# Spacing the gathers: two additions per gather in the first part, and a wait for a product before every second gather in the later parts

## The chip, the cores and the metric

One core of a Trainium2 chip runs the kernel. The metric is the device time in microseconds. A profile is one further execution, recorded by the hardware profiler. Five engines work beside each other and meet only at semaphores: TensorE (PE in the rows; PEld its weight loads), VectorE (DVE), ScalarE (ACT), GpSimd (POOL) and SyncE (SP), which only starts transfers here.

## The reference

For 2048 rows, 32 embedding tables are looked up (`e[b, f] = tbl_f[ids[b, f]]`, 64 numbers each). From the 32 vectors of a row come 32 sums, and for each of the 496 pairs i < j the number `e_i^T K_ij e_j`, with a 64 x 64 matrix of its own for each pair. These 528 numbers and 16 dense features go through a small network, all in float32:

```python
outer = jnp.einsum('bpd,pde,bpe->bp', xi, kernels, xj)
z = jnp.concatenate([jnp.sum(x, axis=-1), outer], axis=1)
h = jnp.concatenate([z, dense_ctx], axis=1)
h = jnp.maximum(h @ W_top1 + b_top1, 0.0)
h = jnp.maximum(h @ W_top2 + b_top2, 0.0)
y = h @ W_top3
```

## The kernel before

**Parts, stages, gathers.** The 2048 rows are done in 8 parts (`q`) of 256 rows, which are two tiles of 128 rows. A stage is a pair of tables; a part has 16 stages. For each stage four indirect DMAs (two tiles x two tables) fetch 128 rows of 64 numbers each into the tile `gathered`, so a part has 64 gathers and the kernel 512, numbered k = 0 to 511 in the order of POOL's program (L322). `gathered` holds the 16 stages of one part: a gather of the next part writes over the stage of the part before.

**Steps and products.** Each part has 64 steps, 512 in all. In a step TensorE multiplies transposed embeddings with the matrices of some pairs into a PSUM buffer (three of them, `m_ps`), and VectorE multiplies the result with the other embeddings of the pairs: this is the product of the step, which counts `prod_ready` up by one. 32 steps of a part are "even" (product at L490 from `x_t`; their sums over the 64 numbers are taken by TensorE with the matrix `sel`, L676) and 32 are "turned" (product at L515, straight from `gathered`; their sums are taken by ScalarE, 16 activations for each of 20 steps, L424, or by VectorE, one reduction for each of 12, L523). The order of the steps is written out by hand (`TURNED_FIRST` for part 0, `TURNED_LATER` for the others). Steps 0 to 3 of part 0 need stages up to 3, the turned steps of the columns 1, 2 and 3 need stages 4 to 7, 8 to 11 and 12 to 15: they begin in part 0 with steps 4, 20 and 36, in the later parts with steps 1, 18 and 32.

**From a gather to a step.** TensorE transposes a stage (two stages at a time from part 1 on; L568), ScalarE copies it to `x_t` (L368). The transposes of a later part lie between its steps and the last steps of the part before: stages 0 to 5 before its first step, 6 and 7 behind step 2, 8 and 9 behind step 8, 10 and 11 behind step 20, 12 and 13 behind step 31, 14 and 15 behind step 43. The small network of a part runs in the gaps of the next one.

**POOL's program.** Four gathers are in flight. Before gather k, POOL waits for the landing of gather k - 4 (`halve`, L292). From part 1 on, POOL also adds the two halves of the gathered 64 numbers (one addition of 32 for each gather, `x_halved`) and of each two gathers the quarters (`fold`, L302, `x_folded`), and VectorE reduces the 16 that are left to the sum of x (L474). In part 0 POOL adds nothing: there VectorE takes the sums from `gathered` (L465), and VectorE, TensorE and the turned products wait for the landings themselves. Before the first gather of a stage in a later part, POOL waits until the stage's old content has been read: its transpose, its half or sum, and the last turned product that reads its column (`LAST_TURNED`):

```python
if a // COLS in LAST_TURNED[q - 1]:
    pool.wait_ge(prod_ready, (q - 1) * NS + LAST_TURNED[q - 1][a // COLS] + 1)
```

These three columns come free behind steps 16, 30 and 61 of the part before, so POOL issues its gathers in bursts with pauses between them.

SP's queue loads the matrices (`k_sb`, L343) in ten pieces, the later ones behind ScalarE's first copies to `x_t`, then the weights of the network.

Of the kernel before, what the change touches and what calls it, by code (L numbers as in the profile page):

```python
# [5 lines left out]
B, F, D = 2048, 32, 64  # L6
DENSE, H1, H2 = 16, 512, 256
P = 128
NQ = 8
QB = B // NQ  # L10
TILES = QB // P
STAGES = F // 2
GATHERS = 2 * TILES
GR = STAGES
XR = 2 * STAGES
IN_FLIGHT = 4
# [2 lines left out]
BD = 1  # L19
MR = 3  # L20
COLS = 4


def pair_index(i, j):
# [24 lines left out]
for _a in range(STAGES):  # L49
    for _m in range(_a):  # L50
        if (_a // COLS, _m) not in TURNED:
            _rest.append((_a, _a, _m, _m))
        if len(_rest) == 2:
            EVEN.append(sorted(_rest, key=lambda e: e[2]))
            _rest = []
    if _a % COLS == COLS - 1:
        EVEN.append([(_b - 1, _b, _b - 1, _b) for _b in (_a - 2, _a)])
# [28 lines left out]
for _what, _i in STEPS[0]:  # L86
# [3 lines left out]
    elif _i % TILES == 0:  # L90
        K_AT[_what, _i // TILES] = _n
        _n += COLS
NK = _n
# [9 lines left out]
NB = NG // GROUPS_OF_BLOCK  # L103
TURNED_OF_BLOCK = P // (4 * COLS)
ZB = len(TURNED) // TURNED_OF_BLOCK
# [54 lines left out]
SUM_BEHIND = (3, 3, 4, 4)  # L160
PIECE = 4 * COLS // len(SUM_BEHIND)
KEEPS = {}
# [22 lines left out]
def dlrm_tower(nc, ids, tables, kmat, dense_t, w1, b1, w2, b2, w3, out):  # L185
    fp32, i32 = mybir.dt.float32, mybir.dt.int32
    ALU = mybir.AluOpType
    ACT = mybir.ActivationFunctionType
    AX = mybir.AxisListType

    ctx = ExitStack()
    with ctx:
# [6 lines left out]
        def sem(name):  # L199
            return ctx.enter_context(nc.semaphore(name))  # L200
# [3 lines left out]
        gathered = sb("gathered", [P, TILES, GR, 2 * D])  # L204
        x_half = sb("x_half", [P, TILES, 2, D // 2])
        x_fold = sb("x_fold", [P, GR, TILES, 2, D // 4])
        prod = sb("prod", [P, PR, 2, 2 * QB])
        turned_act = sb("turned_act", [P, BA, 2, COLS * P])
        turned_dve = sb("turned_dve", [P, BD, 2, COLS * P])
        z_turned = sb("z_turned", [P, 2, TILES, ZB * P])  # L210
        z_sb = sb("z_sb", [P, 2, NZ, QB])
        z_nat = sb("z_nat", [P, 2, TILES, SUM_ROWS])
# [25 lines left out]
        gather_landed = [sem(f"gather_landed{r}") for r in range(IN_FLIGHT)]  # L238
# [3 lines left out]
        prod_ready = sem("prod_ready")  # L242
        reduced = sem("reduced")
        x_halved = sem("x_halved")
        x_folded = sem("x_folded")
        x_summed = sem("x_summed")
# [9 lines left out]
        y_stored = sem("y_stored")  # L256

        LAST = NQ - 1
        FIRST_K = STAGES * GATHERS

        def place(what, q, n):

# [11 lines left out]
        @block.gpsimd  # L274
        def _(pool):
            nc.gpsimd.memset(ident[:], 0.0).then_inc(zeroed, 1)
            pool.wait_ge(zeroed, 1)
            nc.gpsimd.affine_select(out=ident[:], in_=ident[:], compare_op=ALU.not_equal, fill=1.0,
                                    base=0, pattern=[[-1, P]], channel_multiplier=1).then_inc(consts_ready, 1)
            pool.wait_ge(idx_loaded, 16)  # L280


            def halve(k):
                G, n = divmod(k, GATHERS)
                t, f = divmod(n, 2)
                at = gathered[:, t, G % GR, f * D:(f + 1) * D]
                pool.wait_ge(gather_landed[k % IN_FLIGHT], (k // IN_FLIGHT + 1) * 16)
                if k < FIRST_K:
                    return
                if k >= FIRST_K + GATHERS:  # L290
                    pool.wait_ge(x_folded, (k - GATHERS - FIRST_K) // 2 + 1)
                nc.gpsimd.tensor_tensor(x_half[:, t, f, :], at[:, 0:D // 2], at[:, D // 2:D], ALU.add).then_inc(x_halved, 1)  # L292

            def fold(j):

                G, t = divmod(j, TILES)
                if 2 * j < FIRST_K:
                    return
                pool.wait_ge(x_halved, 2 * j + 2 - FIRST_K)
                if t == 0:  # L300
                    pool.wait_ge(x_summed, G - GR + 1)
                nc.gpsimd.tensor_tensor(x_fold[:, G % GR, t, :, :], x_half[:, t, :, 0:D // 4],  # L302
                                        x_half[:, t, :, D // 4:D // 2], ALU.add).then_inc(x_folded, 1)

            for k in range(NQ * STAGES * GATHERS):
                G, n = divmod(k, GATHERS)
                q, a = divmod(G, STAGES)
                t, f = divmod(n, 2)
                if k >= IN_FLIGHT:
                    halve(k - IN_FLIGHT)  # L310
                if k > IN_FLIGHT and (k - IN_FLIGHT) % 2 == 0:
                    fold((k - IN_FLIGHT) // 2 - 1)
                if n == 0 and G >= GR:
                    pool.wait_ge(tr_filled, place_of_stage(q - 1, a))
                    if q == 1:
                        pool.wait_ge(x_summed, G - GR + 1)
                    else:
                        pool.wait_ge(x_halved, (G - GR + 1) * GATHERS - FIRST_K)
                    if a // COLS in LAST_TURNED[q - 1]:

                        pool.wait_ge(prod_ready, (q - 1) * NS + LAST_TURNED[q - 1][a // COLS] + 1)
                nc.gpsimd.indirect_dma_start(  # L322
                    out=gathered[:, t, G % GR, f * D:(f + 1) * D], out_offset=None, in_=tables[2 * (STAGES - 1 - a) + f],
                    in_offset=bass.IndirectOffsetOnAxis(ap=idx[:, k:k + 1], axis=0),
                ).then_inc(gather_landed[k % IN_FLIGHT], 16)
            for k in range(NQ * STAGES * GATHERS - IN_FLIGHT, NQ * STAGES * GATHERS, 2):
                fold(k // 2 - 1)
                halve(k)
                halve(k + 1)
            fold(NQ * STAGES * TILES - 1)  # L330

        @block.sync
        def _(sp):
# [119 lines left out]
        def _(dve):  # L453
# [5 lines left out]

            def sum_x(q, a, n):  # L460
                G = q * STAGES + a
                if q == 0:
                    for landed in gather_landed:
                        dve.wait_ge(landed, (G + n) * GATHERS // IN_FLIGHT * 16)
                    nc.vector.tensor_reduce(z_nat[:, 0, :, 2 * a:2 * a + 2],  # L465
                                            gathered[:, :, G % GR, :].rearrange("p t (f n) -> p t f n", n=D),
                                            axis=AX.X, op=ALU.add).then_inc(x_summed, 1)
                    return
                dve.wait_ge(x_folded, (G + n - STAGES) * TILES)
                if q >= 2 and a == 0:  # L470

                    dve.wait_ge(tr_filled, place("xsum", q - 2, 0))
                at = G % GR
                nc.vector.tensor_reduce(z_nat[:, q % 2, :, 2 * a:2 * a + 2 * n].rearrange("p t (s f) -> p s t f", f=2),  # L474
                                        x_fold[:, at:at + n, :, :, :], axis=AX.X, op=ALU.add).then_inc(x_summed, n)
# [18 lines left out]
            def turned_product(q, i):  # L494
                c, t = divmod(i, TILES)
                p, first = q * NS + STEP_OF[q]["turned", i], COLS * TURNED[c][0]
                if t == 0 and q == 0:
                    for landed in gather_landed:
                        dve.wait_ge(landed, (first + COLS) * GATHERS // IN_FLIGHT * 16)
                elif t == 0:  # L500
                    dve.wait_ge(x_halved, (q * STAGES + first + COLS) * GATHERS - FIRST_K)
                dve.wait_ge(step_done, p + 1)
                if BY_VECTOR[i]:
                    r = q * NTD + RANK[i]
                    to = turned_dve[:, r % BD, :, :]
                    if r >= BD:
                        dve.wait_ge(summed_dve, r - BD + 1)
                else:
                    r = q * NTA + RANK[i]
                    to = turned_act[:, r % BA, :, :]  # L510
                    if r >= BA:
                        dve.wait_ge(summed_act, len(SUM_BEHIND) * (r - BA + 1))
                at = (q * STAGES + first) % GR
                other = gathered[:, t, at:at + COLS, :].rearrange("p c n -> p (c n)").unsqueeze(1).to_broadcast([P, 2, COLS * P])
                nc.vector.tensor_tensor(to, m_ps[:, p % MR, :, :], other, ALU.mult).then_inc(prod_ready, 1)  # L515
# [34 lines left out]
        def _(pe):  # L550
# [6 lines left out]

            def transpose(q, a):
                G, n = q * STAGES + a, STAGES_AT_ONCE[q]
                if q == 0:  # L560
                    for landed in gather_landed:
                        pe.wait_ge(landed, (G + n) * GATHERS // IN_FLIGHT * 16)
                else:
                    pe.wait_ge(x_halved, (G + n) * GATHERS - FIRST_K)
                free_tr("x", q, a)
                for c in range(n):
                    for t in range(TILES):
                        last = nc.tensor.transpose(tr[:, c, t * P:(t + 1) * P], gathered[:, t, (G + c) % GR, :], ident[:])  # L568
                last.then_inc(tr_filled, 1)
# [222 lines left out]
```

## Time and profile before

| | us |
|---|---|
| median of 3 runs | 1181.68 (1181.34 to 1192.89) |
| the profiled execution | 1184.09 |
| its span, first to last instruction | 1182.3 |
| TensorE busy in it | 911.7 |
| VectorE busy | 725.8 |
| ScalarE busy | 712.7 |
| POOL busy | 652.6 |
| mean granted clock of TensorE | 0.893 of full speed |

The profiled execution is 2.4 us over the median, and its span leaves 1.8 us of it outside the first and the last instruction. Busy time is added up over stretches of different kind, so a share of it doesn't say what an engine waits for in one of them; the windows below do, each a stretch from one time to another, counted from the start of the span. "Issue" and "remote" as the cause of a wait mean that the profile shows no event that ended it.

### The profile page before, as it was taken

The page shows a single profiled execution, that of the slowest core. Times are in us where ns is not written, and L with a number is a line of the kernel's source. Part 1 is how long each engine was busy: PE and PEld are TensorE (multiplying, and loading weights), DVE is VectorE, ACT ScalarE, POOL GpSimd, SP SyncE. Part 2 cuts the span into 40 slices and gives each one's busy share as a digit, 9 for nine tenths or more (in the row PEclk, how much of TensorE's full clock was granted, in tenths as well). Part 3 has the DMA queues.
Part 4 walks back from the last instruction along what each step waited for, and adds up shares of the span by engine and source line. Part 5 has one row for each costly group of instructions (what it writes and reads, how often), then busy time and mean ns, then how long its engine had stood idle before and what let it go on. Part 6 is the DMA issues. An engine that isn't in the chain of part 4 may idle for free.

```text
span 1182.3 us, 20855 instructions
## 1 busy us (share of the span) xinstructions
PE 911.7 (77%) x5904; PEld 487.6 (41%) x5904; DVE 725.8 (61%) x684; ACT 712.7 (60%) x5282; POOL 652.6 (55%) x1190
## 2 busy tenths in 40 slices
PE   1413877967898688967889778986789777898998
PEld 0201433434453344534445345542445434454565
DVE  0201777844695566845667466864559555687994
ACT  0011767656773577735776467745677457775995
POOL 6775454488708766287643886177770885615000
PEclk9755898977899799998889898997889978899999
DMA  4411300001001000011000110000000110000000
GB/s 140 129 26 35 127 16 13 12 22 22 19 2 22 19 19 16 7 22 19 17 12 11 23 21 18 6 17 20 19 19 2 21 22 16 17 7 15 1 2 1
DMA packets 19972, 28.78 MB, mean 24 GB/s; under 512 B 8968, under 2 KB 9616, under 8 KB 18960
## 3 DMA queue, kind: packets, MB, share of 16 engines
q0 software_dynamic: 16384, 16.81, 7.0%
q1 hardware_dynamic: 3472, 10.63, 2.6%
q8 instruction: 48, 0.79, 0.3%
q14 instruction: 68, 0.56, 0.1%
HBM read 27.40 MB, written 0.01 MB: 23 GB/s over the span
## 4 chain that ended last, share of the span: by engine, by line
PE 52%; another core or an unknown queue 15%; issue 15%; DVE 10%; ACT 4%; DMA 2%; POOL 1%; DVEq 0%
PE m_ps L646 16%; PE m_ps L662 15%; PE acc L676 10%; PE tr L587 5%; DVE prod L490 4%; ACT turned_act L424 3%; DVE turned_act L515 3%; PE tr L601 2%; PE tr L568 2%; DMA gathered<-in_tbl,idx 2%; DVE turned_dve L515 1%; DVE z_turned L523 1%; POOL gathered L322 1%; PE m_ps L648 1%
## 5 line engine op out<-in xcount | busy, mean ns | idle before, releaser
L322 POOL DMA_INDIRECT gathered<-in_tbl,idx x512 | 489.4, 956 | 416.5 <-DVE turned_act L515 252.0
L424 ACT ACTIVATE turned_act<-turned_act 128x64 f32<-128x64 f32 x2560 | 613.8, 243 | 45.1 <-DVE turned_act L515 21.4
L424 ACT ACTIVATION_READ_ACCUMULATOR turned_act<-turned_act 128x1 f32 x2560 | 485.2, 190 | 20.3 <-issue 17.7
L490 DVE TENSOR_TENSOR prod<-m_ps,x_t 128x1024 f32<-128x1024 f32 x256 | 311.4, 1219 | 213.5 <-remote 131.0
L646 PE MATMUL m_ps<-x_t,k_sb 64*128 64x256 f32 x1024 | 310.9, 430 | 151.2 <-issue 90.4
L662 PE MATMUL m_ps<-k_sb,x_t 64*128 64x512 f32 x1024 | 288.3, 642 | 57.1 <-DVE turned_dve L515 23.4
L646 PEld LDWEIGHTS m_ps<-x_t,k_sb 64*128 64x128 f32 x1024 | 197.0, 206 | 297.0 <-issue 192.5
L648 PE MATMUL m_ps<-x_t,k_sb 64*128 64x256 f32 x1024 | 313.7, 431 | 0.7 <-issue 0.7
L515 DVE TENSOR_TENSOR turned_act<-m_ps,gathered 128x1024 f32<-128x1024 f32 x160 | 193.1, 1218 | 116.8 <-remote 82.9
L648 PEld LDWEIGHTS m_ps<-x_t,k_sb 64*128 64x128 f32 x1024 | 196.5, 206 | 2.4 <-issue 2.1
L676 PE MATMUL acc<-prod,sel 128*32 128x256 f32 x2048 | 180.4, 439 | 9.7 <-issue 4.5
L515 DVE TENSOR_TENSOR turned_dve<-m_ps,gathered 128x1024 f32<-128x1024 f32 x96 | 117.3, 1222 | 77.0 <-remote 62.9
L662 PEld LDWEIGHTS m_ps<-k_sb,x_t 64*128 64x128 f32 x1024 | 97.7, 196 | 156.4 <-issue 109.2
L368 ACT ACTIVATE x_t<-tr 128x512 f32<-128x512 f32 (+1 forms) x72 | 39.3, 545 | 188.2 <-remote 112.6
L292 POOL TENSOR_TENSOR x_half<-gathered 128x32 f32<-128x32 f32 x448 | 117.1, 261 | 9.7 <-remote 1.2
L523 DVE TENSOR_REDUCE z_turned<-turned_dve 128x16 f32<-128x1024 f32 x96 | 116.0, 1209 | 0.0
L676 PEld LDWEIGHTS acc<-prod,sel 128*32 128x32 f32 x2048 | 63.0, 120 | 106.4 <-issue 73.5
L587 PE MATMUL tr<-z_sb,w_sb 128*128 128x256 f32 x280 | 73.7, 413 | 8.4 <-ACT x_t L368 5.4
L568 PE MATMUL tr<-ident,gathered 128*128 128x128 f32 x256 | 48.0, 297 | 38.0 <-DMA gathered<-in_tbl,idx 34.3
L587 PEld LDWEIGHTS tr<-z_sb,w_sb 128*128 128x128 f32 x280 | 55.2, 206 | 34.5 <-issue 18.6
L302 POOL TENSOR_TENSOR x_fold<-x_half 128x32 f32<-128x32 f32 x224 | 57.1, 255 | 3.4 <-remote 3.2
L568 PEld LDWEIGHTS tr<-ident,gathered 128*128 128x128 f32 x256 | 27.7, 144 | 69.0 <-issue 58.1
(37 smaller groups left out, 159.9 us busy)
## 6 DMA issues: line engine op xcount, KB each, us to landing
gathered<-in_tbl,idx POOLq DMA_INDIRECT x512
k_sb<-in_kmat SPq DMA_DIRECT2D x7, 1024.0 KB, 5.6
w_sb<-in_w SPq DMA_DIRECT2D x1, 1280.0 KB
k_sb<-in_kmat SPq DMA_DIRECT2D x2, 256.0 KB, 3.3
k_sb<-in_kmat SPq DMA_DIRECT2D x1, 512.0 KB
w_sb<-in_w SPq DMA_DIRECT2D x1, 512.0 KB
idx<-in_ids SPq DMA_DIRECT2D x1, 256.0 KB, 2.8
z_sb<-in_dense_t SPq DMA_DIRECT2D x8, 16.0 KB
```

Of the source, the lines that this page charges most:

```text
L292: nc.gpsimd.tensor_tensor(x_half[:, t, f, :], at[:, 0:D // 2], at[:, D // 2:D], ALU.add).then_inc(x_halved, 1)
L322: nc.gpsimd.indirect_dma_start(out=gathered[:, t, G % GR, f * D:(f + 1) * D], out_offset=None, in_=tables[2 * (STAGES - 1 - a) + f], in_of ...
L424: last = nc.scalar.activation(row, row, ACT.Copy, accum_out=z_turned[:, q % 2, t, 16 * c + n:16 * c + n + 1])
L490: nc.vector.tensor_tensor(prod[:, r % PR, :, :].rearrange("p u (e n) -> p u e n", e=2), m_ps[:, p % MR, :, :].rearrange("p u (e n) -> p u ...
L515: nc.vector.tensor_tensor(to, m_ps[:, p % MR, :, :], other, ALU.mult).then_inc(prod_ready, 1)
L523: nc.vector.tensor_reduce(z_turned[:, q % 2, t, 16 * c:16 * c + 16], turned_dve[:, (q * NTD + RANK[i]) % BD, :, :].rearrange("p f (u n) -> ...
L568: last = nc.tensor.transpose(tr[:, c, t * P:(t + 1) * P], gathered[:, t, (G + c) % GR, :], ident[:])
L587: last = nc.tensor.matmul(to, w1_sb[:, b, n * P:(n + 1) * P], z_sb[:, q % 2, b, :], start=(begin and b == blocks[0]), stop=(end and b == b ...
L646: nc.tensor.matmul(m_ps[:, p % MR, 0, n * QB:(n + 1) * QB], k_sb[0:D, at + n, :], x_t[0:D, slot(q, a0), :], start=True, stop=True)
L648: last = nc.tensor.matmul(m_ps[:, p % MR, 1, n * QB:(n + 1) * QB], k_sb[D:P, at + n, :], x_t[D:P, slot(q, a1), :], start=True, stop=True)
L662: last = nc.tensor.matmul(m_ps[:, p % MR, f, :], x_t[f * D:(f + 1) * D, slot(q, m), t * P:(t + 1) * P], k_sb[f * D:(f + 1) * D, at:at + CO ...
L676: last = nc.tensor.matmul(acc[c * 32:c * 32 + 32, 0:QB], sel[:, 30 - 2 * row:62 - 2 * row], prod[:, (q * NE + e) % PR, u, n * QB:(n + 1) * ...
```

## The change

In part 0, POOL now makes a half and a fold of its own for each gather (two additions per gather) right behind the landing; in the later parts it folds two gathers at once, as before. Transposes, sums of x and turned products of part 0 wait for these as they do in the later parts, and VectorE's sums from `gathered` are gone. From gather 64 on, each even k waits until product k - 40 is done. The old waits for free buffers stay, with the same meaning.

```diff
+LEAD = 40
...
             def halve(k):
...
                 pool.wait_ge(gather_landed[k % IN_FLIGHT], (k // IN_FLIGHT + 1) * 16)
-                if k < FIRST_K:
-                    return
-                if k >= FIRST_K + GATHERS:
-                    pool.wait_ge(x_folded, (k - GATHERS - FIRST_K) // 2 + 1)
+                if k >= GATHERS:
+                    pool.wait_ge(x_folded, k - GATHERS + 1)
                 nc.gpsimd.tensor_tensor(x_half[:, t, f, :], at[:, 0:D // 2], at[:, D // 2:D], ALU.add).then_inc(x_halved, 1)
...
+            def fold(k):
+                G, n = divmod(k, GATHERS)
+                t, f = divmod(n, 2)
+                pool.wait_ge(x_halved, k + 1)
+                if n == 0 and G >= GR:
+                    pool.wait_ge(x_summed, G - GR + 1)
+                nc.gpsimd.tensor_tensor(x_fold[:, G % GR, t, f, :], x_half[:, t, f, 0:D // 4],
+                                        x_half[:, t, f, D // 4:D // 2], ALU.add).then_inc(x_folded, 1)
+
+            def fold_two(k):
+                G, n = divmod(k, GATHERS)
+                pool.wait_ge(x_halved, k + 2)
+                if n == 0 and G >= GR:
+                    pool.wait_ge(x_summed, G - GR + 1)
+                nc.gpsimd.tensor_tensor(x_fold[:, G % GR, n // 2, :, :], x_half[:, n // 2, :, 0:D // 4],
+                                        x_half[:, n // 2, :, D // 4:D // 2], ALU.add).then_inc(x_folded, 2)
...
                 if k >= IN_FLIGHT:
                     halve(k - IN_FLIGHT)
-                if k > IN_FLIGHT and (k - IN_FLIGHT) % 2 == 0:
-                    fold((k - IN_FLIGHT) // 2 - 1)
+                if IN_FLIGHT < k <= STAGES * GATHERS + IN_FLIGHT:
+                    fold(k - IN_FLIGHT - 1)
+                elif k > IN_FLIGHT and k % 2 == 0:
+                    fold_two(k - IN_FLIGHT - 2)
                 if n == 0 and G >= GR:
                     pool.wait_ge(tr_filled, place_of_stage(q - 1, a))
-                    if q == 1:
-                        pool.wait_ge(x_summed, G - GR + 1)
-                    else:
-                        pool.wait_ge(x_halved, (G - GR + 1) * GATHERS - FIRST_K)
+                    pool.wait_ge(x_halved, (G - GR + 1) * GATHERS)
                     if a // COLS in LAST_TURNED[q - 1]:
 
                         pool.wait_ge(prod_ready, (q - 1) * NS + LAST_TURNED[q - 1][a // COLS] + 1)
+                if n % 2 == 0 and k >= STAGES * GATHERS:
+                    pool.wait_ge(prod_ready, k - LEAD)
                 nc.gpsimd.indirect_dma_start(
...
             def sum_x(q, a, n):
                 G = q * STAGES + a
-                if q == 0:
-                    for landed in gather_landed:
-                        dve.wait_ge(landed, (G + n) * GATHERS // IN_FLIGHT * 16)
-                    nc.vector.tensor_reduce(z_nat[:, 0, :, 2 * a:2 * a + 2],
-                                            gathered[:, :, G % GR, :].rearrange("p t (f n) -> p t f n", n=D),
-                                            axis=AX.X, op=ALU.add).then_inc(x_summed, 1)
-                    return
-                dve.wait_ge(x_folded, (G + n - STAGES) * TILES)
+                dve.wait_ge(x_folded, (G + n) * GATHERS)
...
             def turned_product(q, i):
...
-                if t == 0 and q == 0:
-                    for landed in gather_landed:
-                        dve.wait_ge(landed, (first + COLS) * GATHERS // IN_FLIGHT * 16)
-                elif t == 0:
-                    dve.wait_ge(x_halved, (q * STAGES + first + COLS) * GATHERS - FIRST_K)
+                if t == 0:
+                    dve.wait_ge(x_halved, (q * STAGES + first + COLS) * GATHERS)
...
             def transpose(q, a):
                 G, n = q * STAGES + a, STAGES_AT_ONCE[q]
-                if q == 0:
-                    for landed in gather_landed:
-                        pe.wait_ge(landed, (G + n) * GATHERS // IN_FLIGHT * 16)
-                else:
-                    pe.wait_ge(x_halved, (G + n) * GATHERS - FIRST_K)
+                pe.wait_ge(x_halved, (G + n) * GATHERS)
```

## Rows read from the trace of the kernel before

**Rows 1.** Span and busy time of each engine, from the page.

```profile
span 1182.3 us, 20855 instructions
...
PE 911.7 (77%) x5904; PEld 487.6 (41%) x5904; DVE 725.8 (61%) x684; ACT 712.7 (60%) x5282; POOL 652.6 (55%) x1190
```

**Rows 2.** Windows of VectorE's products: from:to length, busy (xcount), granted clock, DMA share, GB/s.

```profile
47.00:105.60 58.60, 2.45 (x2) 0.59 0.14 35
0.00:105.60 105.60, 7.35 (x6) 0.72 0.29 86
0.00:145.30 145.30, 29.73 (x25) 0.73 0.30 93
440.00:449.00 9.00, 5.95 (x6) 1.00 0.11 23
637.60:646.60 9.00, 4.07 (x5) 1.00 0.10 20
495.50:504.50 9.00, 3.60 (x4) 1.00 0.10 21
440.00:463.50 23.50, 10.76 (x10) 0.93 0.11 22
495.50:543.10 47.60, 18.39 (x16) 0.91 0.11 23
605.40:637.60 32.20, 25.27 (x22) 1.00 0.01 3
145.30:1104.70 959.40, 527.83 (x447) 0.91 0.08 16
1104.70:1164.00 59.30, 45.54 (x41) 1.00 0.01 2
0.00:495.50 495.50, 225.20 (x191) 0.85 0.14 38
```

**Rows 3.** The same view, of L322 on POOL, the gathers.

```profile
47.00:105.60 58.60, 42.22 (x45) 0.59 0.14 35
440.00:463.50 23.50, 15.12 (x16) 0.93 0.11 22
495.50:543.10 47.60, 30.65 (x32) 0.91 0.11 23
0.00:495.50 495.50, 228.98 (x240) 0.85 0.14 38
```

**Rows 4.** Timeline of VectorE in part 0: start, length, instruction, idle before it.

```profile
65.96 1.22 DVE L515 TENSOR_TENSOR turned_act<-m_ps,gathered 128x1024 f32<-128x1024 f32 x1 [18.96 <-remote]
...
105.79 1.22 DVE L490 TENSOR_TENSOR prod<-m_ps,x_t 128x1024 f32<-128x1024 f32 x1 [27.88 <-remote]
```

**Rows 5.** Timeline of ScalarE in part 0.

```profile
98.77 0.26 ACT L424 ACTIVATE turned_act<-turned_act 128x64 f32<-128x64 f32 x1 [1.20 <-issue]
```

**Rows 6.** Timeline of POOL, last bare gathers of part 0, then gathers with additions.

```profile
84.40 0.94 POOL L322 DMA_INDIRECT gathered<-in_tbl,idx  x1 [0.30 <-issue]
...
92.18 0.96 POOL L322 DMA_INDIRECT gathered<-in_tbl,idx  x1 [0.16 <-issue]
93.16 0.26 POOL L292 TENSOR_TENSOR x_half<-gathered 128x32 f32<-128x32 f32 x1
93.37 0.25 POOL L302 TENSOR_TENSOR x_fold<-x_half 128x32 f32<-128x32 f32 x1
93.78 0.96 POOL L322 DMA_INDIRECT gathered<-in_tbl,idx  x1 [0.16 <-issue]
```

**Rows 7.** Timeline of all engines: gather 3, and VectorE's sum of stage 0.

```profile
7.70 0.94 POOL L322 DMA_INDIRECT gathered<-in_tbl,idx  x1 [0.30 <-issue]
...
10.23 0.42 DVE L465 TENSOR_REDUCE z_nat<-gathered 128x4 f32<-128x256 f32 x1 [8.40 <-DMA gathered<-in_tbl,idx]
```

**Rows 8.** The page's group of VectorE's sums in part 0.

```profile
L465 DVE TENSOR_REDUCE z_nat<-gathered 128x4 f32<-128x256 f32 x16 | 6.6, 413 | 31.9 <-DMA gathered<-in_tbl,idx 31.9
```

**Rows 9.** View of waits: engine, line, waited for, us in total, times, longest.

```profile
POOL gathered L322 <- DVE turned_act L515: 252.0, 15, 32.0
```

More of the change, by code:

```diff
@@ L258, in dlrm_tower @@
         LAST = NQ - 1
-        FIRST_K = STAGES * GATHERS
         def place(what, q, n):
@@ L287, in halve @@
                 pool.wait_ge(gather_landed[k % IN_FLIGHT], (k // IN_FLIGHT + 1) * 16)
-                if k < FIRST_K:
-                    return
-                if k >= FIRST_K + GATHERS:
-                    pool.wait_ge(x_folded, (k - GATHERS - FIRST_K) // 2 + 1)
+                if k >= GATHERS:
+                    pool.wait_ge(x_folded, k - GATHERS + 1)
                 nc.gpsimd.tensor_tensor(x_half[:, t, f, :], at[:, 0:D // 2], at[:, D // 2:D], ALU.add).then_inc(x_halved, 1)
-            def fold(j):
-                G, t = divmod(j, TILES)
-                if 2 * j < FIRST_K:
-                    return
-                pool.wait_ge(x_halved, 2 * j + 2 - FIRST_K)
-                if t == 0:
-                    pool.wait_ge(x_summed, G - GR + 1)
-                nc.gpsimd.tensor_tensor(x_fold[:, G % GR, t, :, :], x_half[:, t, :, 0:D // 4],
-                                        x_half[:, t, :, D // 4:D // 2], ALU.add).then_inc(x_folded, 1)
+            def fold(k):
[3 more added lines that the diff above has]
+                if n == 0 and G >= GR:
+                    pool.wait_ge(x_summed, G - GR + 1)
+                nc.gpsimd.tensor_tensor(x_fold[:, G % GR, t, f, :], x_half[:, t, f, 0:D // 4],
[7 more added lines that the diff above has]
+                                        x_half[:, n // 2, :, D // 4:D // 2], ALU.add).then_inc(x_folded, 2)
             for k in range(NQ * STAGES * GATHERS):
@@ L326, in _ @@
             for k in range(NQ * STAGES * GATHERS - IN_FLIGHT, NQ * STAGES * GATHERS, 2):
-                fold(k // 2 - 1)
+                fold_two(k - 2)
                 halve(k)
                 halve(k + 1)
-            fold(NQ * STAGES * TILES - 1)
+            fold_two(NQ * STAGES * GATHERS - 2)
         @block.sync
@@ L461, in sum_x @@
                 G = q * STAGES + a
-                if q == 0:
-                    for landed in gather_landed:
-                        dve.wait_ge(landed, (G + n) * GATHERS // IN_FLIGHT * 16)
-                    nc.vector.tensor_reduce(z_nat[:, 0, :, 2 * a:2 * a + 2],
-                                            gathered[:, :, G % GR, :].rearrange("p t (f n) -> p t f n", n=D),
-                                            axis=AX.X, op=ALU.add).then_inc(x_summed, 1)
-                    return
-                dve.wait_ge(x_folded, (G + n - STAGES) * TILES)
+                dve.wait_ge(x_folded, (G + n) * GATHERS)
                 if q >= 2 and a == 0:
```

## The prediction

> **What bounds the kernel now.** I read the page first for the span and the shares [rows 1]: TensorE is busy for 77% of 1182.3 us, VectorE for 61%, ScalarE for 60%, POOL for 55%. No engine is full, so something makes them wait. The views after that are windows in which I counted the products (the 512 multiplications on VectorE, one for each step) and beside them the gathers.
>
> The reader is to see that the pace hangs on whether POOL is issuing gathers. In 32.2 us without a gather 22 products were made, and 41 in the 59.3 us at the end, which have none either [rows 2]: 1.46 and 1.45 us for a product. In a burst of 32 gathers 16 products took 47.6 us, in one of 16 gathers 10 took 23.5 us [rows 2, 3]: 2.98 and 2.35 us. In the first part, where POOL issues gathers without an addition between them, 2 products were made in 58.6 us beside 45 gathers [rows 2, 3]. There VectorE stood still for 18.96 and 27.88 us before a product [rows 4], and ScalarE, whose next instruction needed nothing but its predecessor, stood idle for 1.20 us before an instruction of 0.26 us [rows 5], a dozen times in a row from 86 to 103 us. So while POOL issues, the other engines start their instructions late. What holds them the trace doesn't say; what it costs it does.
>
> Put as a price, the time lost to one gather is (window - products x 1.46) / gathers: (47.6 - 23.4) / 32 = 0.76 us in the long burst, (23.5 - 14.6) / 16 = 0.56 us in the short one, (58.6 - 2.9) / 45 = 1.24 us in the first part. It falls at the start of a burst, after a rest: of nine bursts the first 9 us hold 6 products in five, 5 in three and 4 in one (one row of each kind stands in [rows 2]), 49 products in 81 us. With a gather each 1.5 us that is 54 gathers at (81 - 71.5) / 54 = 0.18 us. Over the whole middle, 447 products took 959.4 us [rows 2], 2.146 us each.
>
> **The change, part by part.**
>
> *Additions in the first part.* 64 halves and 64 folds are added on POOL. A bare gather there takes 0.94 us after a gap of 0.30, a period of 1.25 us; one followed by a half and a fold takes from 92.18 to 93.78, 1.60 us [rows 6]. So gathers 0 to 63 take 64 x 0.35 = 22 us longer, and gather 63 is issued at about 84.4 + 22 = 106 us. Transposes, VectorE's sums and the turned products now wait for the half of a gather, which POOL does after it has issued three more: 3 x 1.6 + 1.6 = 6.4 us after the issue, where the landing released them after 10.23 - 7.70 = 2.5 us [rows 7]. Steps 0 to 3 need gather 15, step 4 needs gather 31 (about 3.8 + 31 x 1.6 + 6.4 = 60 us), step 20 gather 47 (85 us), step 36 gather 63 (111 us). VectorE loses 16 sums of 0.41 us [rows 8] and gets smaller ones instead; it stands idle here, so I put that at nothing. The SP queue's loads of k wait for ScalarE's copies, not for POOL; nothing is moved past them.
>
> What is late decides: before, only 6 products were done at 105.6 us and the 25th at 145.3 [rows 2]. After, 4 are done at about 60 us. If the other 45 us run at the price of the long burst, 0.76 us in each 1.6 us, a product takes 1.46 x 1.6 / 0.84 = 2.8 us and 20 are done at 106; then gather 64 must wait for product 24, POOL falls silent, and 24 are done at 112. With the price of the bare gathers, 1.24 us, there are 11 at 106 and 24 at 125. If all stops as it did before, 4 at 106 and 24 at 106 + 20 x 1.46 = 135; the other end is 94 us, data alone. I take 118, between the first two: the additions are those of the bursts, but ScalarE was still waiting 1.20 us before each instruction when the first halves were running [rows 5, 6].
>
> *The wait.* Gather k (even, from 64) is issued when product k - 40 is done. It binds: at 495.5 us 240 gathers were issued and 191 products made [rows 2, 3], a lead of 49, and after the 32 of the next burst it is 65. The 252 us in which POOL waited for the last reader of a buffer [rows 9] become waits for a product. From product 24 to product 471 a pair of gathers goes out for each two products; POOL needs 2 x 1.5 = 3.0 us for it, and that is a floor of 1.5 us for a product. Behind the waiting gather stand the halves and folds of up to four landed gathers. Their readers are TensorE's transposes, the turned products on VectorE and the sums of x. Half K is done once product K - 37 is made and one more gather (about 1.5 us) is issued. The nearest reader is the transpose of stages 8 and 9 behind step 8, which TensorE can reach 2 products ahead: it needs gather 39, so product 2 of the part, a margin of 4 products; the turned products of step 32 need gather 63, so product 26, a margin of 6. Even at 1.5 us for a product that is 6 us against 1.5. So I put the lateness of data at nothing; if POOL falls back by 4 products, it is no longer nothing.
>
> *The price of a gather in pairs* is not shown by this trace. The ends are 0.18 us (the start of a burst, after rests of up to 32 us [rows 9]) and 0.76 us (the long burst, no rest). Pairs at a pace of 1.9 us rest 2 x 1.9 - 3.0 = 0.8 us: more than no rest, less than those. Neither end is nearer, so I take the middle, 0.47 us, a little under that of the burst of 16. A product then takes 1.46 + 0.47 = 1.93 us.
>
> *A rule against this.* ScalarE and TensorE stand still beside POOL's gathers [rows 4, 5]. The Trainium skill, SBUF — State Buffer, section "SBUF: two separate sides", says that on the engines' side only the port pair shared by VectorE and GpSimd makes anyone wait, and that TensorE and ScalarE wait for nobody. By that rule spacing the gathers buys nothing, and only the longer first part is left: 1184.1 + 22 = 1206 us. ScalarE's waits of 1.20 us speak against reading the rule as all there is, so it gets a small chance below.
>
> **The sum**, in the terms of the profiled execution: before 145.3 + 959.4 + 59.3 + 18.3 (from 1164 to the end) = 1182.3 us. After: 118 + 447 x 1.93 + 59.3 + 18.3 = 118 + 862.7 + 77.6 = 1058 us, and with the 1.8 us that lie around the span 1060. The median of the runs before, 1181.68, is 2.4 us under the profiled execution's 1184.09, so I say 1058.
>
> **Rivals.**
> 1. *Spacing buys nothing on average, the first part still gains.* The stalls are a fixed toll, 2.146 us for a product however the gathers lie. For it: the number of gathers is the same, and slack at the start of a burst may only be a queue that has to be refilled. Against it: 0.18 beside 0.76. Time: 118 + 959.4 + 77.6 + 1.8 = 1157 us; 1151 to 1174 with 112 to 135 at the start.
> 2. *No rest is long enough (the slow one).* Place: each pair in the later parts. The engines never refill, each gather costs the 0.76 us of the long burst, and the pauses of 32 us that ran at 1.46 are gone. Time: 135 + 447 x 2.22 + 79.4 = 1207 us. It decides from a price of 0.74 us: (1184.1 - 79.4 - 118) / 447 - 1.46 = 0.75 with my start, 0.71 with the late one. Against it: even the burst of 16 has 0.56.
> 3. *POOL isn't the cause.* The stalls stand at fixed steps of each part (the same gap behind the start of like bursts), the wait changes only when data arrives, and the gathers of the first part come 22 us later: 1206 us. Against it: the 58.6 us with 2 products [rows 2]: POOL issues a gather only when the fourth before it has landed, so their data were there.
> 4. *The wait doesn't bind*, so that only the first part changes: excluded by the lead of 49 to 65, except in the first 24 products.
>
> **How the numbers follow.** Forecast (a price from 0.25 to 0.65 us) 0.76; rival 1 0.12; rival 2 0.07; rival 3 0.05. The forecast's own range: 112 + 447 x 1.71 + 79.4 = 956 to 130 + 447 x 2.11 + 79.4 = 1153. To reach half of rival 1 I go up to 1165, and as prices under 0.26 are unlikely, down to 960. A change under 1% of 1182 (12 us) counts as none here: the three runs before lie 11.5 us apart. Faster: the forecast and most of rival 1, 0.86; same: the late end of rival 1 and the early ends of 2 and 3, 0.05; slower: 0.09. The likeliest, 1058, is the forecast's.
>
> **What would show it.** In the profile after: POOL's gathers spread over each part with a wait for VectorE before each second one, and none of the 32 us pauses; in the first 106 us some 20 products instead of 6; a windowed pace near 1.93 us from the 24th product to the 471st, the last 41 products unchanged at 1.45; gaps of 2 to 6 us on VectorE gone or rare, and a granted clock above the 0.91 of the middle [rows 2]. Wrong would be: gaps as long as before in spite of the spacing (rival 1 or 2), products at step 8 or 32 of a part that wait for POOL's halves (data too late), or a first part in which everything stops until gather 63 is out.

## The result: 994 us, 16% faster than before

The changed kernel takes 994.31 us (median of 10 runs, 989.55 to 1000.59) beside 1181.85 us for the kernel before; the ratio is 0.839, with a 95% interval of 0.835 to 0.842. The profiled execution took 990.41 us, 3.9 us under that median; 1.8 us of it lie around the span.

The page of the changed kernel, span and busy time:

```profile
span 988.6 us, 21166 instructions
...
PE 846.9 (86%) x5904; PEld 468.3 (47%) x5904; DVE 716.9 (73%) x684; ACT 691.6 (70%) x5282; POOL 681.4 (69%) x1318
```

The engines do the same work in less time: TensorE's share rises from 77 to 86%, and its mean granted clock from 0.893 to 0.95. TensorE's busy time falls by 65 us [rows 1] while its granted clock is higher, VectorE's hardly changes, and POOL's grows by the 29 us of the added instructions.

Windows of VectorE's products after (from:to length, busy (xcount), granted clock, DMA share, GB/s), which answer to [rows 2]:

```profile
0.00:105.60 105.60, 40.83 (x35) 0.92 0.38 120
57.20:105.60 48.40, 35.88 (x31) 0.96 0.33 104
105.00:142.00 37.00, 17.30 (x15) 0.89 0.12 23
92.20:909.90 817.70, 521.70 (x447) 0.95 0.10 20
909.90:969.20 59.30, 45.53 (x41) 1.00 0.01 3
200.00:800.00 600.00, 384.15 (x329) 0.95 0.10 20
```

and of the gathers in three of them, which answer to [rows 3]:

```profile
57.20:105.60 48.40, 28.31 (x30) 0.96 0.33 104
105.00:142.00 37.00, 22.98 (x24) 0.89 0.12 23
92.20:909.90 817.70, 434.94 (x455) 0.95 0.10 20
```

At 105.6 us 35 products have been begun, where there were 6 [rows 2]. The 25th ends at 92.2 us, where it was 145.3. A window also counts a product that its edge cuts: the one begun at 909.83 us stands in two of the windows above. It is the 472nd and ends at 911.0 us, as the 472nd of the kernel before ends at 1104.7. Up to there 447 products take 818.8 us, 1.83 us each, where it was 2.146, and 77.6 us follow, as before. So the time is 92.2 + 818.8 + 77.6 = 988.6 us against 145.3 + 959.4 + 77.6 = 1182.3: 53 us were gained at the start and 141 in the middle.

POOL in part 0 after the change, in order of time (start, length, instruction, idle before it), to be laid beside [rows 6]:

```profile
60.59 0.95 POOL L326 DMA_INDIRECT gathered<-in_tbl,idx  x1 [0.16 <-POOL x_fold L297]
61.57 0.26 POOL L289 TENSOR_TENSOR x_half<-gathered 128x32 f32<-128x32 f32 x1
61.77 0.23 POOL L297 TENSOR_TENSOR x_fold<-x_half 128x16 f32<-128x16 f32 x1
62.16 0.95 POOL L326 DMA_INDIRECT gathered<-in_tbl,idx  x1 [0.16 <-POOL x_fold L297]
```

From the end of one gather (60.59 + 0.95 = 61.54) to the start of the next are 0.62 us, where a bare gather had 0.30. And in a later part:

```profile
404.03 0.95 POOL L326 DMA_INDIRECT gathered<-in_tbl,idx  x1 [0.16 <-issue]
405.00 0.27 POOL L289 TENSOR_TENSOR x_half<-gathered 128x32 f32<-128x32 f32 x1
405.42 0.95 POOL L326 DMA_INDIRECT gathered<-in_tbl,idx  x1 [0.16 <-issue]
406.39 0.27 POOL L289 TENSOR_TENSOR x_half<-gathered 128x32 f32<-128x32 f32 x1
406.60 0.26 POOL L305 TENSOR_TENSOR x_fold<-x_half 128x32 f32<-128x32 f32 x1
409.04 0.96 POOL L326 DMA_INDIRECT gathered<-in_tbl,idx  x1 [2.18 <-DVE prod L487]
```

Within a pair the gap is 0.44 us (404.98 to 405.42); behind the pair POOL waits, here 2.18 us for a product. Of the waits in the whole trace these are to be read against [rows 9] and [rows 4]:

```profile
PEld m_ps L636 <- issue: 93.1, 239, 5.2
...
POOL gathered L326 <- DVE prod L487: 62.4, 35, 3.5
...
DVE prod L487 <- remote: 48.2, 24, 7.0
...
DVE turned_dve L509 <- remote: 22.2, 6, 3.9
```

The same view of the kernel before has, beside [rows 9]:

```profile
PEld m_ps L646 <- issue: 192.5, 245, 31.7
...
DVE prod L490 <- remote: 131.0, 47, 27.9
```

In place of the 252 us in 15 waits for a buffer POOL now waits 134.5 us for products, in 73 waits of at most 3.5 us. VectorE's longest unexplained wait fell from 27.88 to 7.0 us, and the unexplained waits of TensorE's weight loads for the even steps from 192.5 to 93.1 us.

### The profile page after: what moved, and what is told of

Read it like the earlier page. It is cut to its first block, busy times and chain, and to the rows that moved or that the text cites. A ratio compares the mean times of both kernels' runs of the same rounds, so it can differ in the third digit from the quotient of the medians.

```text
span 988.6 us, 21166 instructions
## 1 busy us (share of the span) xinstructions
PE 846.9 (86%) x5904; PEld 468.3 (47%) x5904; DVE 716.9 (73%) x684; ACT 691.6 (70%) x5282; POOL 681.4 (69%) x1318
## 4 chain that ended last, share of the span: by engine, by line
PE 63%; DVE 12%; issue 10%; POOL 7%; another core or an unknown queue 7%; DVEq 0%; ACT 0%; DMA 0%; POOLq 0%
PE m_ps L652 20%; PE m_ps L636 18%; PE acc L666 11%; PE tr L577 7%; DVE prod L487 5%; POOL gathered L326 5%; DVE turned_act L509 3%; PE tr L558 3%; PE tr L591 2%; DVE z_turned L517 2%; DVE turned_dve L509 2%; POOL x_half L289 1%; PE m_ps L638 1%; POOL x_fold L297 1%
## 5 line engine op out<-in xcount | busy, mean ns | idle before, releaser
L636 PE MATMUL m_ps<-x_t,k_sb 64*128 64x256 f32 x1024 | 288.2, 407 | 36.2 <-DVE prod L487 21.0
L652 PE MATMUL m_ps<-k_sb,x_t 64*128 64x512 f32 x1024 | 275.5, 633 | 45.2 <-DVE turned_dve L509 24.3
L638 PE MATMUL m_ps<-x_t,k_sb 64*128 64x256 f32 x1024 | 289.6, 408 | 0.2 <-issue 0.2
L636 PEld LDWEIGHTS m_ps<-x_t,k_sb 64*128 64x128 f32 x1024 | 189.0, 196 | 166.1 <-issue 93.1
L638 PEld LDWEIGHTS m_ps<-x_t,k_sb 64*128 64x128 f32 x1024 | 188.8, 196 | 0.6 <-issue 0.6
L666 PE MATMUL acc<-prod,sel 128*32 128x256 f32 x2048 | 162.2, 411 | 4.8 <-issue 2.6
L652 PEld LDWEIGHTS m_ps<-k_sb,x_t 64*128 64x128 f32 x1024 | 92.6, 190 | 129.8 <-issue 74.9
L289 POOL TENSOR_TENSOR x_half<-gathered 128x32 f32<-128x32 f32 x512 | 134.2, 262 | 11.5 <-DMA gathered<-in_tbl,idx 2.5
L666 PEld LDWEIGHTS acc<-prod,sel 128*32 128x32 f32 x2048 | 59.7, 114 | 87.9 <-issue 59.7
L577 PE MATMUL tr<-z_sb,w_sb 128*128 128x256 f32 x280 | 68.8, 393 | 0.0
L577 PEld LDWEIGHTS tr<-z_sb,w_sb 128*128 128x128 f32 x280 | 51.6, 193 | 21.4 <-issue 14.6
```

What stands on the lines that cost most here:

```text
L577: last = nc.tensor.matmul(to, w1_sb[:, b, n * P:(n + 1) * P], z_sb[:, q % 2, b, :], start=(begin and b == blocks[0]), stop=(end and b == b ...
L636: nc.tensor.matmul(m_ps[:, p % MR, 0, n * QB:(n + 1) * QB], k_sb[0:D, at + n, :], x_t[0:D, slot(q, a0), :], start=True, stop=True)
L638: last = nc.tensor.matmul(m_ps[:, p % MR, 1, n * QB:(n + 1) * QB], k_sb[D:P, at + n, :], x_t[D:P, slot(q, a1), :], start=True, stop=True)
L652: last = nc.tensor.matmul(m_ps[:, p % MR, f, :], x_t[f * D:(f + 1) * D, slot(q, m), t * P:(t + 1) * P], k_sb[f * D:(f + 1) * D, at:at + CO ...
L666: last = nc.tensor.matmul(acc[c * 32:c * 32 + 32, 0:QB], sel[:, 30 - 2 * row:62 - 2 * row], prod[:, (q * NE + e) % PR, u, n * QB:(n + 1) * ...
```

## The experiments

Two readings of [rows 2] were left by the prediction. In the one, the **rest theory**, a few gathers cost little and a long row of them much, so pauses between pairs help. In the other, the **gap theory**, what counts is how long POOL pauses between the end of one gather and the start of the next: 0.30 us in the first part before, 0.44 and 0.64 us in turn in its bursts, 0.62 us with two additions for each gather.

**1. The two halves of the change alone.** The additions of part 0 without the wait:

```diff
-                if n % 2 == 0 and k >= STAGES * GATHERS:
-                    pool.wait_ge(prod_ready, k - LEAD)
```

> The change with its wait taken out: two additions per gather in part 0, the later parts without a wait for a product. Gap theory (what a gather costs the other engines hangs on how long POOL pauses before the next gather: 0.30 us bare, 0.42 and 0.62 us in turn with three additions for two gathers, 0.62 us with two additions each): part 0 as after the change (25 products at 92 us, 35 at 106), then the bursts of before at 2.15 us a product: 106 + 436 x 2.15 + 79 + 2 = 1124 us. Rest theory (a few gathers cost little, a long row of them much, whatever stands between them): the same here. Additive with the next run if the two halves of the change don't help each other.

And the kernel before with these two lines added:

> The kernel before with the wait alone: part 0 without additions, every second gather from 64 on waits for the product 40 behind it. Later parts as after the change, 1.83 us a product. Part 0: all stalls as before until gather 63 is out (84 us, 6 products), then POOL falls silent until product 24, so the 25th comes at 84 + 19 x 1.46 = 112 us: 112 + 447 x 1.83 + 79 + 2 = 1011 us. If the stall of part 0 outlasts POOL's silence (25th product at 145 us as before): 1044 us.

Measured: the additions alone 1149.42 us, ratio 0.964 (0.959 to 0.968) to the kernel before on the same chip; the wait alone 1011.98 us, ratio 0.852 (0.847 to 0.856). Products of the first (two windows) and of the second (three):

```profile
0.00:105.60 105.60, 40.84 (x35) 0.90 0.37 120
200.00:800.00 600.00, 315.66 (x267) 0.89 0.07 17
```

```profile
0.00:105.60 105.60, 17.13 (x15) 0.74 0.29 92
0.00:121.20 121.20, 29.77 (x26) 0.77 0.32 105
200.00:800.00 600.00, 385.92 (x332) 0.95 0.08 20
```

The additions alone give part 0 its 35 products and do nothing for the later parts: 267 products in 600 us where the kernel before has 276 in the same window. Over the whole middle (25th product at 92.7 us, 472nd at 1071.3) it is 2.19 us a product in place of the expected 2.15, and the run came out 25 us over its expectation. The wait alone gives the later parts their pace, 332 in 600 us (1.81 us; the change has 329). But it gains in part 0 as well:

```profile
83.65 0.94 POOL L325 DMA_INDIRECT gathered<-in_tbl,idx  x1 [0.30 <-issue]
120.45 0.94 POOL L325 DMA_INDIRECT gathered<-in_tbl,idx  x1 [35.86 <-DVE prod L493]
```

Gather 63 is issued at 83.65 us, then POOL is silent for 35.86 us until product 24 is made. Up to gather 63 both kernels do the same. Then, in one profile of each, with POOL silent 11 products begin from 88.9 to 105.6 us, while the kernel before, whose POOL goes on issuing, begins none between 76.4 and 105.8. The 25th product comes at 121 us instead of 145. The forecast of 1011 us was met by two misses that cancel: the 25th product was expected at 112 us, and the later parts are a little quicker than the 1.83 us assumed. So the gains don't add up: 3.6% and 14.8% alone, 16.1% together. The wait carries most of the change, and what the additions bring on top is the 29 us from 121 to 92; by the ratios 1.3% of the time is left of it, some 16 us, as the later parts of the wait alone are a little quicker.

**2. Gap or rest.** Two additions for each gather in all parts, without and with the wait (the loop of the second; the first also loses the two lines above):

```diff
-                if IN_FLIGHT < k <= STAGES * GATHERS + IN_FLIGHT:
+                if IN_FLIGHT < k:
                     fold(k - IN_FLIGHT - 1)
-                elif k > IN_FLIGHT and k % 2 == 0:
-                    fold_two(k - IN_FLIGHT - 2)
...
```

> Two additions per gather in all parts and no wait: POOL runs in bursts again, one gather each 1.57 us. Gap theory: a gather then costs next to nothing also in a burst, 1.5 to 1.6 us a product: 92 + 447 x 1.55 + 79 + 2 = 866 us, 840 to 890. Rest theory: long rows of gathers cost what they cost before (0.56 to 0.76 us each), 2.15 us a product: 1134 us.

> The change with two additions per gather in all parts, the wait kept: pairs of gathers spread over the parts and 0.62 us before each. Gap theory: 1.5 to 1.65 us a product, 92 + 447 x 1.6 + 81 = 888 us, equal to or slower than the run without the wait. Rest theory: 1.83 us a product as after the change, a little more for the 0.13 us longer pair: 990 to 1020 us.

Measured: 919.72 us without the wait (four executions, 905.19 to 926.03; the profiled one is the fastest), ratio 0.774 (0.770 to 0.778), and 900.01 us with it (893.75 to 903.62), ratio 0.755 (0.750 to 0.760). Products and gathers of the first, products of the second:

```profile
200.00:800.00 600.00, 426.89 (x366) 0.99 0.10 23
```

```profile
200.00:800.00 600.00, 364.98 (x380) 0.99 0.10 23
```

```profile
200.00:800.00 600.00, 432.13 (x370) 0.99 0.10 22
```

Without the wait for a product POOL issues one gather after the other, 380 in 600 us, and still 366 products are made beside them: 1.64 us each, where the bursts of before had 2.35 to 2.98. The price of a gather, by the prediction's formula, is (600 - 366 x 1.46) / 380 = 0.17 us. The rest theory gave 1134 us for this run: that a long row of gathers must cost much is refuted. The gap theory's 866 us was too low by 54: it took 1.55 us a product, less than the 600 / 380 = 1.58 us that POOL itself needs for a gather here. With the wait the kernel is up to 2% faster, 20 us by the medians but 5 us by the profiled executions (905.19 and 899.83 us); whether the wait still helps here isn't settled. This version beats the changed kernel by 94 us.

Nor does the gap theory cover everything. In the kernel before and with the wait alone half of the gaps are short (between 200 and 800 us 134 of 273 are under 0.5 us, and 161 of 329), yet a gather costs (600 - 276 x 1.46) / 274 = 0.72 us in the one and (600 - 332 x 1.46) / 329 = 0.35 us in the other. Spreading the pairs thus lowers the price with the gaps inside them as they were; why, these runs don't show.

**3. The wait before each gather.** If the gap decides and not the additions, a wait that spreads single gathers should do, without more work on POOL:

```diff
-                if n % 2 == 0 and k >= STAGES * GATHERS:
+                if k >= STAGES * GATHERS:
```

> The change with the wait before every gather instead of every second one; additions as in the change (two in part 0, three for two gathers later). If the gap before the next gather decides, whatever fills it: at 1.6 us a product the gathers come 1.6 us apart, each 0.96 us long, so every gap is 0.64 us without more work on POOL, and the pace is that of two additions everywhere, 1.6 to 1.65 us: 92 + 447 x 1.62 + 81 = 897 us, 885 to 915. If it is the second addition itself that helps: 1.83 us a product as after the change, 994 us.

> Two additions per gather in all parts and the wait before every gather. The gap theory sees nothing left to gain beside the run with two additions everywhere and a wait for each pair (900 us): the gaps are 0.62 us or more already, 890 to 905 us. If a price still falls with longer or more even gaps: down to 1.55 us a product, 866 us.

Measured: 968.86 us on the changed kernel, ratio 0.818 (0.813 to 0.823), and 899.02 us with two additions in all parts, ratio 0.759 (0.754 to 0.763). Products of the one and of the other, and three gathers of the first:

```profile
200.00:800.00 600.00, 395.96 (x339) 0.97 0.09 20
```

```profile
200.00:800.00 600.00, 426.94 (x367) 0.98 0.10 22
```

```profile
415.10 0.96 POOL L326 DMA_INDIRECT gathered<-in_tbl,idx  x1 [0.16 <-POOL x_fold L305]
...
416.50 0.96 POOL L326 DMA_INDIRECT gathered<-in_tbl,idx  x1 [0.16 <-issue]
...
419.50 0.96 POOL L326 DMA_INDIRECT gathered<-in_tbl,idx  x1 [1.56 <-DVE turned_dve L509]
```

The first missed its 897 us. The timeline shows why: products come in clumps, and when several have been made POOL finds the wait already met and issues the next gather at once. Between 415.10 + 0.96 and 416.50 the gap is 0.44 us; from 417.46 to the next at 419.50 it is 2.04. Of 400 gaps in the middle of the kernel (from gather 80 on) 151 are under 0.5 us, where the change has about half. Its pace lies where that puts it: 600 / 339 = 1.77 us, between 1.82 with half of the gaps short and 1.62 to 1.64 with none. The second shows that where no gap is short, finer spacing brings nothing.

**4. What fills the gap, and how long it must be.** In the kernel before, POOL writes one or two memsets behind each gather of part 0, to a tile that nothing reads in that part; TensorE and VectorE wait for the landings as before, and there is no wait for products. With two memsets of 128 columns (the tile and the semaphore `spaced` are declared above):

```diff
                 if k < FIRST_K:
+                    if k:
+                        pool.wait_ge(spaced, 2 * k)
+                    nc.gpsimd.memset(spare[:], 0.0).then_inc(spaced, 1)
+                    pool.wait_ge(spaced, 2 * k + 1)
+                    nc.gpsimd.memset(spare[:], 0.0).then_inc(spaced, 1)
                     return
...
```

> The kernel before, with two memsets of a spare tile on POOL in place of the additions in part 0; transposes, sums and turned products of part 0 wait for the landings as before; no wait for a product. If the gap decides: part 0 runs as with two additions, 25th product at 85 to 95 us, in all some 1145 us as with the additions alone. If it helps that the readers wait for POOL's halves instead of the landings: 25th product at 145 us, 1185 to 1205 us.

> The same with one memset per gather: a gap of some 0.4 us, like that behind a single addition in the bursts. If the price climbs steeply below 0.6 us: a gather costs 0.8 us or more, at most 14 products at 106 us, 25th product at 115 to 140 us. If any POOL instruction between two gathers is enough: 25th product at 85 to 95 us.

> The same with two memsets of 2 columns: two instructions, a gap of about 0.4 to 0.45 us. Length of the gap: 6 to 12 products at 106 us, 1175 to 1190 us. Number of instructions: 35 products, 1147 us.

> The kernel before, with one memset of 384 columns (of a tile that part 0 doesn't use) on POOL behind each gather of part 0: one instruction, a gap of about 0.6 us, estimated from the 0.20 us of 128 columns and the gap of 0.39 us beside it. If the length of the gap decides: some 35 products at 106 us and about 1147 us in all, as with two short memsets. If the number of POOL instructions between two gathers matters too: 6 to 8 products, about 1185 us.

> The same with 256 columns, a gap of about 0.5 us, between the 0.42 us that left 8 products at 106 us and the 0.64 us that gave 36. If the loss falls evenly with the gap: some 18 products. If it falls at a step, 8 or 35.

Measured, one execution each: 1147.02, 1186.32, 1182.31, 1152.13 and 1182.33 us in this order; the kernel before took 1183.34 (median of 7) on the chip of the first two, and 1190.05, 1191.36 and 1191.36 in one execution on those of the others. Two more versions, with a tile of their own of 416 and of 272 columns, found no room in SBUF and have no time; the last two runs above write to `x_fold` instead. The windows up to 105.6 us, in the order of the gap: one memset of 128 columns, two of 2, one of 256, one of 384, two of 128:

```profile
0.00:105.60 105.60, 7.35 (x6) 0.73 0.27 85
```

```profile
0.00:105.60 105.60, 9.79 (x8) 0.71 0.29 84
```

```profile
0.00:105.60 105.60, 15.92 (x13) 0.76 0.30 94
```

```profile
0.00:105.60 105.60, 40.64 (x35) 0.89 0.37 121
```

```profile
0.00:105.60 105.60, 42.12 (x36) 0.92 0.37 120
```

| POOL between two gathers of part 0 | gap, median (us) | products begun at 105.6 us |
|---|---|---|
| nothing (before) | 0.30 | 6 |
| one memset, 128 columns | 0.39 | 6 |
| two memsets, 2 columns | 0.42 | 8 |
| one memset, 256 columns | 0.49 | 13 |
| one memset, 384 columns | 0.60 | 35 |
| a half and a fold (the change) | 0.61 | 35 |
| two memsets, 128 columns | 0.64 | 36 |

The two single memsets on either side of the rise, in POOL's timeline, first 256 and then 384 columns:

```profile
59.52 0.95 POOL L328 DMA_INDIRECT gathered<-in_tbl,idx  x1 [0.17 <-POOL x_fold L292]
60.47 0.33 POOL L292 MEMSET x_fold<- 128x256 f32 x1
60.96 0.95 POOL L328 DMA_INDIRECT gathered<-in_tbl,idx  x1 [0.17 <-POOL x_fold L292]
```

```profile
60.29 0.95 POOL L328 DMA_INDIRECT gathered<-in_tbl,idx  x1 [0.16 <-POOL x_fold L292]
61.25 0.43 POOL L292 MEMSET x_fold<- 128x384 f32 x1
61.84 0.95 POOL L328 DMA_INDIRECT gathered<-in_tbl,idx  x1 [0.16 <-POOL x_fold L292]
```

0.11 us more before each gather turn 13 products into 35. Number and kind of POOL's instructions don't matter here: two tiny memsets do no better than their 0.42 us, one long memset does as well as two additions. Nor does it matter what the readers wait for, since here they wait for the landings as before. The loss neither falls evenly nor at one step: little changes up to 0.42 us (with 0.39 the 25th product comes at 147.8 us, later than the 115 to 140 expected), a part is regained at 0.49, nearly all at 0.60.

## Why the prediction held, and where it missed

**The cause held.** The forecast was that POOL's gathers hold up the other engines and that spacing them gives time back. The runs with memsets show it for part 0 with nothing else changed. The memsets compute nothing that is used, and with a second one 39 us of the 1186 are gone. For the later parts the run with two additions everywhere shows it. What holds the engines remains open; no run here shows it. The Trainium skill, SBUF — State Buffer, section "SBUF: two separate sides", has TensorE and ScalarE wait for nobody and only VectorE contend with GpSimd. The reading that spacing would then buy nothing is refuted by the 994 us; whether these stalls arise at SBUF's ports at all, of which the rule speaks, the runs don't tell.

**The size of part 0 missed.** The 25th product was put at 118 us, from the price of the long burst, 0.76 us a gather, and that of the bare ones. It came at 92.2, even before the 94 us given as the end where data alone decide (POOL's period is 1.57 us, not 1.60). That price was the failed term: from 57.2 to 105.6 us 31 products were made beside 30 gathers, (48.4 - 31 x 1.46) / 30 = 0.10 us. I had taken the additions of the bursts and those of part 0 for the same spacing. In the bursts every second gap is 0.44 us. The windows above have the two side by side: from 105 to 142 us, when the changed kernel folds by twos and its wait isn't yet binding, 15 products take 37 us beside 24 gathers, 0.63 us a gather.

**The price in pairs came near by luck.** 0.47 us was taken, the middle between two ends; measured are 818.8 / 447 - 1.46 = 0.37 us for a product. It lay inside the forecast's 0.25 to 0.65, and 44 us come from it, 26 from the start: 1058 became 988.6 in the span. But the lower end, 0.18 us at the start of a burst, was a miscount. The three windows of 9 us in [rows 2] hold 5.95, 4.07 and 3.60 us of products, about 5, 3.3 and 3 of them at 1.22 us each, and not 6, 5 and 4, since those cut by an edge were counted whole. With 6 gathers in each the price is then 0.28, 0.70 and 0.77 us. The last two bursts follow pauses of 32 us, the first one of 7.4 us: after the longest rest a gather cost as much as in the long burst, so the trace did not show that a rest makes gathers cheap. The experiments say what a large part of the price comes with, the short gap inside each pair: without it the price is 0.16 to 0.18 us. In the longer windows the same miscount moves a price by less than 0.1 us.

**The wait.** It was said to bind from product 24. At gather 64 product 34 had been made already (105 us), and it bound only from about gather 88, at 142 us, so the stretch between was one more burst.

**The signs.** Gathers spread over the parts, no 32 us pauses, more products by 106 us (35; some 20 were expected), an unchanged end of 77.6 us and a granted clock of 0.95 in the middle against 0.91 came as said. That VectorE's gaps of 2 to 6 us would be gone or rare did not: between 145 and 900 us I count 40 of more than 2 us after and 47 before, with 120 us together in place of 174. With two additions everywhere and the wait there are 9.

**The rivals.** Rival 1, a fixed toll for each gather, falls by the middle's 1.83 us, rival 2 likewise, rival 3 by the memsets. Data came late nowhere in the later parts that the sum would feel: between 100 and 910 us VectorE waited 4.5 us for POOL's halves and TensorE 3.9.

## What to carry to other kernels

Look at the pace of a kernel's unit of work beside the pace of POOL's gathers before believing any share of busy time; where the first drops as the second rises, suspect the gathers although no engine is full, and count only what lies wholly in a window when it is short. Then measure the gap that POOL leaves between two gathers, and fill it before you move work: in part 0 here 0.6 us was enough and 0.5 us wasn't, and useful additions filled it as well as idle memsets. A wait that ties the gathers to the consumer's progress spreads them, but it doesn't open the short gaps inside a group; two additions after every gather gave 920 us here without the wait and 900 with it, where the wait alone gave 1012.

## What was not expected of the hardware

The steepness: between a gap of 0.49 us and one of 0.60 us behind gathers of 0.95 us the other engines go from 13 products to 35 in the same time. And it reaches instructions that wait for nothing from POOL: in part 0 of the kernel before ScalarE waits 1.20 us before instructions that depend on nothing but their predecessor [rows 5], while with gaps of 0.61 us and POOL issuing without a pause the kernel runs at 1.64 us a product and a granted clock of 0.99. No transfer of code stands behind that stall: between 52 and 118 us the trace has only the gathers and SyncE's loads on the DMA queues. Whether the edge lies at a length of the gap, at a share of the time, 0.60 in 1.55 us, or at the pace of several gathers in a row, these runs don't tell apart, since the gathers always took the same 0.95 us.
